# Splitting the negated maxima on GpSimd, and pacing scatters and gathers, in a convolution, attention and experts kernel

**Profiler page.** The page is one execution under the profiler, slowest core; times in us unless marked ns, Lnnn a source line. Parts: engine busy times, 40 slices in busy tenths (PEclk is TensorE's granted clock), DMA queues, the critical chain, the costliest instruction groups (busy, mean ns, idle before and its releaser), DMA issues. The chain is left out here.

```text
span 4685.1 us, 73722 instructions
## 1 busy us (share of the span) xinstructions
PE 3809.6 (81%) x21809; PEld 2017.7 (43%) x21809; DVE 3225.4 (69%) x6577; ACT 2175.2 (46%) x3800; POOL 1898.7 (41%) x2023
## 2 busy tenths in 40 slices
PE   2489888888888889888838993588888886999999
PEld 0222222222222222222216882355555554777777
DVE  8488777887777778777616665455555566877777
ACT  3236555665555556555626772122222223444444
POOL 1101222212232222132234553466555553777776
PEclk9679988998999899899978996799998898999999
DMA  2111101211221011121013331010000001000000
GB/s 92 27 27 27 35 23 24 36 28 36 36 36 35 19 30 32 31 36 36 11 34 113 104 104 41 18 28 27 25 26 26 27 21 31 25 22 22 22 22 23
DMA packets 98449, 166.15 MB, mean 35 GB/s; under 512 B 27904, under 2 KB 33288, under 8 KB 98072
## 3 DMA queue, kind: packets, MB, share of 16 engines
q1 hardware_dynamic: 81208, 129.14, 11.9%
q0 software_dynamic: 16384, 33.59, 2.6%
q10 hardware_dynamic: 576, 0.02, 0.0%
HBM read 89.70 MB, written 72.97 MB: 35 GB/s over the span
## 5 line engine op out<-in xcount | busy, mean ns | idle before, releaser
L1186 ACT ACTIVATE b_probs<-b_ps_s 128x512 f32<-128x512 f32 x2048 | 1174.1, 596 | 855.8 <-PE b_ps_s L1230 707.0
L983 DVE TENSOR_REDUCE b_maxes<-b_ps_m 128x1 f32<-128x1024 f32 x1024 | 1217.9, 1215 | 434.0 <-PE b_ps_m L1218 336.1
L1230 PE MATMUL b_ps_s<-b_qs,b_ks 99*128 99x512 bf16 x2048 | 813.8, 403 | 160.8 <-issue 69.4
L1218 PE MATMUL b_ps_m<-b_ks,b_qs 96*128 96x512 bf16 x2048 | 663.9, 408 | 120.6 <-DVE b_maxes L983 98.3
L1230 PEld LDWEIGHTS b_ps_s<-b_qs,b_ks 99*128 99x128 bf16 x2048 | 202.1, 99 | 994.4 <-ACT b_probs L1186 713.1
L1957 POOL TENSOR_TENSOR e_act_lo<-e_act,e_act_hi 128x512 fp32r<-128x512 f32 x384 | 523.5, 1363 | 239.2 <-DVE e_act_hi L1886 239.2
L1242 PE MATMUL b_ps_o<-b_probs,b_vs 128*32 128x512 f32 x4096 | 581.5, 641 | 23.4 <-ACT b_probs L1186 22.6
L2158 ACT ACTIVATE e_act<-e_ps_h,e_bias 128x512 f32<-128x512 f32 x384 | 264.4, 689 | 412.2 <-PE e_ps_h L2212 291.0
L2061 DVE TENSOR_TENSOR e_act<-e_act,e_ps_g 128x512 f32<-128x512 f32 x384 | 261.6, 681 | 146.1 <-ACT e_act L2158 146.1
L2745 DVE TENSOR_TENSOR d_inner<-d_ps_s,d_decay 128x512 f32<-128x512 f32 x256 | 169.2, 682 | 240.5 <-remote 119.0
L1218 PEld LDWEIGHTS b_ps_m<-b_ks,b_qs 96*128 96x128 bf16 x2048 | 191.7, 101 | 316.6 <-DVE b_maxes L983 188.4
(11 more groups left out here) (462 smaller groups left out, 7392.9 us busy)
## 6 DMA issues: line engine op xcount, KB each, us to landing
b_qs<-b_q_parts SPq DMA_DIRECT2D x96, 256.0 KB, 9.0
c_xin<-slots_in SPq DMA_DIRECT2D x71, 256.0 KB, 2.7
slots_out<-c_y_out SPq DMA_DIRECT2D x71, 256.0 KB, 2.0
b_q_parts<-b_qparts SPq DMA_DIRECT2D x16, 768.0 KB, 3.5
a_x<-in_x_dram SPq DMA_DIRECT2D x8, 1024.0 KB, 10.1
normalised_t<-d_xT SPq DMA_DIRECT2D x16, 512.0 KB
e_xb<-normalised_t SPq DMA_DIRECT2D x32, 256.0 KB, 2.8
out_dram<-e_total SPq DMA_DIRECT2D x32, 256.0 KB, 2.0
```

Of the source, the lines that this page charges most:

```text
L983: nc.vector.tensor_reduce(maxes[:, kv, u:u + 1], ps_m[:, u % 2], AX.X, ALU.max).then_inc(m_free, 1)
L1186: nc.scalar.activation(probs[:, s % PROBS, j * HALF:(j + 1) * HALF], ps_s[:, j % 2], ACT.Exp).then_inc(exp_done, 1)
L1218: last = nc.tensor.matmul(ps_m[:, u % 2, half * HALF:(half + 1) * HALF], qs[0:STACK, buffer, h * PX + qt * P:h * PX + qt * P + P], ks[0:ST ...
L1230: nc.tensor.matmul(ps_s[:, j % 2], ks[0:rows, parity, kv * PX + tt * P:kv * PX + tt * P + P], qs[0:rows, parity, h * PX + half * HALF:h * ...
```

**Starting point.**

| | before |
|---|---|
| median of 3 runs | 4683.3 us (4680.76 to 4685.93) |
| the profiled execution: its time, its span | 4686.94 us, 4685.1 us |
| TensorE, VectorE, ScalarE, GpSimd busy | 81%, 69%, 46%, 41% |
| 700 to 1900 us (attention): the same, busy us of 1200 | 1036.70, 921.74, 691.72, 316.19 |
| 2850 to 3850 us (decay): the same, busy us of 1000 | 727.04, 543.77, 243.52, 550.61 |
| granted clock of TensorE in these two | 0.92, 0.85 of full speed |
| scatters; gathers on GpSimd | 256, 247.2 us; 256, 246.8 us |

**Reference program.**

```python
x = x + L0_conv(gn(x))            # spiking gate, 16 x 128 x 32 x 32
x = x + L1_conv(gn(x))            # channel gate
t = to_tokens(x)                  # 16 images of 1024 tokens, 128 channels
t = t + L2_attn(ln(t))            # 8 heads of 16 channels, 2 key/value heads, softmax over 1024 keys
t = t + L2_ffn(ln(t))             # 8 experts, the best 2 of each token, SiLU-gated
t = t + L3_attn(ln(t))            # attention with a decay, causal, in complex phases
t = t + L3_ffn(ln(t))             # 8 experts, the best 2 of each token, GELU
return from_tokens(t)

def L2_attn(x):
    scores = einsum('bqkgd,btkd->bkgqt', q, kk) / sqrt(16)
    attn = softmax(scores, -1)
    return einsum('bkgqt,btkd->bqkgd', attn, v).reshape(b, s, 128) @ Wo
```

**Change tried.** The second and the third bf16 part of the negated maxima, and the rest between them, are formed by GpSimd; VectorE keeps the first part and the first rest, which it reads out of PSUM. On GpSimd the split of the second head comes after the normalisation for the routing, that of the first head of the next image after the normalisation for the image after next.

The 16 scatters of an image are no longer one run: two each are issued after steps 26 and 27 and at step 31, and one each in the first ten steps of the image after. Each of them waits for the first exponential of its step. In the decay stage the gathers were 6, 5 and 5 at the third chunk of parts 1, 2 and 3; now one or two belong to each of the twelve chunks of these parts, and they wait for that chunk's masked scores.

```diff
+            def split_maxima(m, kv):
+                g0 = 5 * (2 * m + kv)
+                wait_apart(pool, mp_step, g0 + 2, passed)
+                nc.gpsimd.tensor_copy(m_parts[:, 1, :], m_rest[:]).then_inc(mp_step, 1)
+                wait_apart(pool, mp_step, g0 + 3, passed)
+                nc.gpsimd.tensor_tensor(m_rest2[:], m_rest[:], m_parts[:, 1, :], ALU.subtract).then_inc(mp_step, 1)
+                wait_apart(pool, mp_step, g0 + 4, passed)
+                nc.gpsimd.tensor_copy(m_parts[:, 2, :], m_rest2[:]).then_inc(mp_step, 1)
...
+                def paced(m, i, s):
+                    if steps and s:
+                        wait_apart(pool, exp_done, GROUP * (STEPS * n + s) + 1, passed)
+                    scatter(m, i, i + 1)
...
+                for s in range(2 * TILES - SOON):          # SOON = 6
+                    if earlier_one:
+                        paced(n - 2, SOON + s, s)
+                    if prepare and s and s <= len(parts):
+                        dst, rows, k, half = parts[s - 1]
+                        part_three(dst, rows, n + 1, k, half)
                 if finish:
                     scales(n - 1, 1)
                     normalise(n - 1, 1)
+                if steps:
+                    split_maxima(n, 1)
+                if finish:
                     count_earlier(n - 1)
                     pick_places(n - 1)
+                    for i in range(SOON - 2):
+                        paced(n - 1, i, SLOTS_AT + 1 + i // 2)
                 if norm_ahead(n):
                     scales(n + 2, 0)
                     normalise(n + 2, 0)
+                if prepare:
+                    split_maxima(n + 1, 0)
                 if finish:
-                    scatter(n - 1)
+                    for i in range(SOON - 2, SOON):
+                        paced(n - 1, i, STEPS - 1)
...
                 dve.wait_ge(mp_step, g0 + 2)
                 dve.sem_inc(x_free, 1)
-                nc.vector.tensor_copy(m_parts[:, 1, :], m_rest[:]).then_inc(mp_step, 1)
-                dve.wait_ge(mp_step, g0 + 3)
-                nc.vector.tensor_tensor(m_rest2[:], m_rest[:], m_parts[:, 1, :], ALU.subtract).then_inc(mp_step, 1)
-                dve.wait_ge(mp_step, g0 + 4)
-                nc.vector.tensor_copy(m_parts[:, 2, :], m_rest2[:]).then_inc(mp_step, 1)
...
-        GATHER_PARTS = ((0, 6), (6, 11), (11, 16))
+        GATHERS_AT = {(1, 0): 2, (1, 1): 1, (1, 2): 2, (1, 3): 1, (2, 0): 1, (2, 1): 1, (2, 2): 2, (2, 3): 1,
+                      (3, 0): 1, (3, 1): 1, (3, 2): 2, (3, 3): 1}
...
                 for a, c, steps, nxt in slots(n):
-                    if c == 2 and a and gathers(n):
-                        gather(n + 2, a - 1)
+                    if a and gathers(n):
+                        first = sum(some for at, some in GATHERS_AT.items() if at < (a, c))
+                        if steps:
+                            wait_apart(pool, inner_done, 4 * (4 * n + a) + c + 1, passed)
+                        gather(n + 2, first, first + GATHERS_AT[a, c])
```

More of the change, by code:

```diff
@@ L591 @@
 SLOTS_AT = 25
+SOON = 6
 FINISH_FILLS = {"wo0": 7, "wo1": 8, "x20": 15, "x21": 16, "logits": 17, "rank": 22}
@@ L915, in pick_places, with scatter @@
                                         ).then_inc(picked_done, 1)
[L917 to L926, removed]
+            def scatter(m, first, last):
+                if first == 0:
+                    pool.wait_ge(slot_done, m + 1)
+                    wait_apart(pool, xn_done[1], 2 * (m + 1), passed)
+                for i in range(first, last):
+                    j = i % TILES
+                    nc.gpsimd.indirect_dma_start(
+                        out=slots_in, out_offset=bass.IndirectOffsetOnAxis(ap=slot[:, i:i + 1], axis=0),
+                        in_=xn[1][:, j * P:(j + 1) * P], in_offset=None).then_inc(scattered, 16)
             def body(n, parity):
                 finish, prepare, steps = parts_of(n)
+                earlier_one = finish and not (isinstance(n, int) and n < 2)
+                def paced(m, i, s):
+                    if steps and s:
+                        wait_apart(pool, exp_done, GROUP * (STEPS * n + s) + 1, passed)
+                    scatter(m, i, i + 1)
                 if isinstance(n, int) and n < 0:
@@ L932, in body @@
                     normalise(0, 0)
[L933 to L936, removed]
+                parts = [(dst, rows, k, half) for k, dst, rows in ((0, q_parts, P), (1, k_parts, KV * DK))
+                         for half in range(2)]
+                for s in range(2 * TILES - SOON):
[4 more added lines that the diff above has]
+                        part_three(dst, rows, n + 1, k, half)
                 if finish:
@@ L944, in body @@
                     normalise(n + 2, 0)
+                if prepare:
+                    split_maxima(n + 1, 0)
                 if finish:
-                    scatter(n - 1)
+                    for i in range(SOON - 2, SOON):
+                        paced(n - 1, i, STEPS - 1)
+                if isinstance(n, int) and n == IMAGES:
+                    scatter(n - 1, SOON, 2 * TILES)
             pool.wait_ge(const, 11)
@@ L2418, in decay_stage @@
         N_LOADS = 20
-        GATHER_PARTS = ((0, 6), (6, 11), (11, 16))
+        GATHERS_AT = {(1, 0): 2, (1, 1): 1, (1, 2): 2, (1, 3): 1, (2, 0): 1, (2, 1): 1, (2, 2): 2, (2, 3): 1,
+                      (3, 0): 1, (3, 1): 1, (3, 2): 2, (3, 3): 1}
+        assert sum(GATHERS_AT.values()) == 2 * TILES
         def positive(eng, s, value):
@@ L2516, in _, with gather @@
         def _(pool):
-            def gather(m, part):
-                if part == 0:
+            def gather(m, first, last):
+                if first == 0:
                     positive(pool, combined, 2 * m)
@@ L2524, in gather @@
                     wait_apart(pool, now_copied, 2 * m + 2, passed)
-                for i in range(*GATHER_PARTS[part]):
+                for i in range(first, last):
                     nc.gpsimd.indirect_dma_start(
@@ L2537, in made @@
                 pool.wait_ge(const, count[0])
-            for part in range(len(GATHER_PARTS)):
-                gather(0, part)
+            gather(0, 0, 2 * TILES)
             made(pool.memset(ones[:], 1.0))
```

**Predicted.** In attention no engine was taken as full: TensorE, VectorE and ScalarE hand on steps of about 3 us, and a laggard stops the others. Gains of 65, 23 and 20 us made 108, less a little for other waits: 4583 us, between 4500 and 4665.

**Outcome.** Faster: a run takes 5.7% less time than it did.

The kernel after took 4418.21 us (median of 8 runs) beside 4682.67 us for the kernel before: a ratio of 0.943, interval 0.9414 to 0.9447. That is 264 us faster; 100 us were forecast.

The account below looks back on a forecast made before the run.

Parts of the forecast that it names:

- the splits: Attention stage: moving three operations off VectorE removes two thirds of TensorE's 98.3 us wait for maxima buffers, 65 us.
- the scatters: End of an image in attention: spread out, they free the path of the maxima rows, 1.5 us times 15 images, 23 us.
- the gathers: Decay stage: one or two a slot shorten ScalarE's wait for the shift, 1 to 2 us an image, some 20 us.
- other waits: Whole kernel: they take over a little of the 108 us summed gain; no separate size given.
- one wait of 3.1 us: Attention, before the next image's first scores, after 16 scatters in a row; half, about 1.5 us, was to come back.
- the later start on GpSimd: Attention: split after the normalisation, 1.5 us together; rows needed several microseconds later, so most of it is hidden.
- The price on GpSimd: Attention: the three moved split operations were taken to cost 1.5 us together on GpSimd.
- The way to the slower side: Attention: split waits for GpSimd's normalisation, rows land late, 1.5 us on each of 32 splits, 4730 us; slower had chance 0.08.

**Why the prediction was right on the side and wrong on the size.**

The forecast was 4583 us, 100 us of gain: 65 us from the splits, 23 from the scatters and 20 from the gathers, less a little for other waits. The measured gain is 264 us, to 4418.21 us. The main cause is that the run of 16 scatters at the end of each image is gone: with these put back in one run, and nothing else, the kernel takes 4637.18 us, a ratio of 0.9837 to the kernel before, where the changed kernel has 0.9419; that is about 196 us of the gain.

**The scatters: the step that failed.** The prediction looked at one wait of 3.1 us before the first score of an image, put it down to maxima rows that were late on a path shared with the scatters, and took half of it back, 23 us in all. The row was misread. That wait stands at the end of the loop's body, which holds two images: the trace has TensorE's sequencer in the loop's branch there for 3.64 us, and such branches of 3.5 to 4.2 us occur four times in the kernel before and four times in the kernel after. The change never touched it. Nor were the maxima rows late: the last increment for their landing that the trace holds came 7.9 us before that score, and in the image before 6.3 us ahead of its first score. The real loss lay in the steps that follow: 11.8 us an image in steps 0 to 2, where scores were made and the engine that takes them was told 2 to 8 us later. Taking the three bare durations of steps 0 to 2 from several images would have shown it: in images 0 and 1 these steps lie before the first scatter and took 11.1 and 10.0 us; in images 2 to 12 they took 23 us in the mean.

**What causes it.** While GpSimd issues indirect transfers in a row, the other engines' signals come late. A semaphore's increment tells an engine that the work it waits for is done; the trace records when each arrives. In the attention stage of the kernel before, of 3462 increments of TensorE outside any scatter 0.3% stand more than 0.3 us behind the matmul that makes them; inside runs of 14 to 16 scatters, 63% of 314 do. (Records can be missing, and then the next one is taken, so the share is rough; the four scores in the kernel before whose exponentials started 2.2 to 7.9 us after they had ended show the delay without them.) ScalarE's increments, 46% of 151 in such runs, and VectorE's, 31% of 105, show it too. In the kernel after, 0.6% of 159 of TensorE's are late beside a scatter that stands alone. But pacing by steps did not part them all: three or four still follow each other at once, 42 times in attention (the two after step 26 and the two after step 27, for one), and beside such short rows 28% of 328 are still late, by up to 7 us.

With 14 additions on GpSimd in place of the run the kernel kept most of its speed (4460.05 us, 21 us above the kernel after by its ratio); with 14 transfers of 64-byte rows it was about as slow as with whole rows (4619.56 us, ratios 0.9855 and 0.9837). So it is neither an occupied GpSimd nor the bytes. Whether it is the rows, the transfers' own completion signals or GpSimd's writing of them was not separated.

**The splits: right mechanism, too large a size.** The prediction moved the three operations that form the second and third part of the maxima off VectorE because they were slow, 2.94 us in place of 0.71 at their fastest, beside GpSimd's normalisation. That holds: of 96, 87 were slow, with an operation of the normalisation beside them for at least 89% of their time, and the nine fast ones stood beside nothing, beside the issue of a scatter or beside the small power operation (128x8) of GpSimd. The first two operations of the split, which read PSUM, kept 0.27 and 0.28 us. The Trainium skill, "SBUF — State Buffer", section "Who interferes with whom", says that VectorE and GpSimd share one pair of ports to SBUF, as an exclusive lock, and that casts in a two-port mode and operations with two SBUF inputs can contend for it. The trace agrees in that just these three grew (0.21 to 0.28 us at their fastest, 0.84 to 1.15 in the median); it does not in the one split whose three operations ran inside the power operation, which reads SBUF for 1.67 us, and kept 0.21, 0.28 and 0.21 us. The forecast of 65 us was for the wait that would go, and that wait of TensorE for a buffer of maxima did fall by 54 us (98.3 to 44.7). What failed is the sentence that the later start on GpSimd is mostly hidden: TensorE now waits 29.6 us for the maxima rows, 0.3 us before. With the splits alone put back on VectorE the kernel took 4472.35 us, 37 us more by its ratio, not 65. The price on GpSimd, 1.5 us estimated for the three operations, was 0.98 of busy time, 1.3 with the waits between them.

**The gathers: right side, half the size, and mostly another mechanism.** 20 us were taken for ScalarE's wait for the shift of GpSimd's normalisation, held up behind a run of gathers. That wait fell by 11 us only (137.4 us in the decay stage before, 126.2 after). With the gathers alone put back in runs of 6, 5 and 5 the kernel took 4474.74 us, 39 us more by its ratio. So the side was right in part by luck. It is the same delay of signals as with the scatters: in the decay stage of the kernel before, 56% of 264 increments of TensorE stand more than 0.3 us late inside runs of five or six gathers, 3% of 663 outside; in the kernel after none of 28 does beside a gather that stands alone. In the decay stage, what fell most is ScalarE's wait of unknown releaser ("remote") for the outputs of the decay attention. In total, times and longest, in the decay stage of the kernel before, after, and with the gathers in runs:

```profile
ACT d_o_chan L2939 <- remote: 152.3, 21, 10.0
```

```profile
ACT d_o_chan L2971 <- remote: 39.9, 12, 3.4
```

```profile
ACT d_o_chan L2968 <- remote: 130.6, 19, 10.6
```

Not all of that is gain: the same engine's wait for these outputs that the profile puts down to the matmuls rose from 183.7 to 267.8 us, so that both together fell by 28 us only. The kernel after still has the delay: where a chunk's wait is already over, its gathers follow the last ones at once. They stand four in a row 43 times, and beside these 50% of 214 increments of TensorE are late. Here VectorE takes scores that ended at 3066.56 only at 3070.73, 4.2 us later:

```profile
3066.06 1.17 PE L3059 MATMUL d_ps_s<-d_q_chan,d_k_chan 32*128 32x128 f32 x32
3066.15 0.94 POOL L2556 DMA_INDIRECT d_y<-slots_out,d_slot_now  x1 [0.30 <-issue]
...
3067.40 0.94 POOL L2556 DMA_INDIRECT d_y<-slots_out,d_slot_now  x1 [0.30 <-issue]
...
3068.65 0.94 POOL L2556 DMA_INDIRECT d_y<-slots_out,d_slot_now  x1 [0.30 <-issue]
...
3070.73 1.29 DVE L2777 TENSOR_TENSOR d_inner<-d_ps_s,d_decay 128x512 f32<-128x512 f32 x2 [5.91 <-remote]
```

**The way to the slower side** that the prediction named was that the split waits for GpSimd's normalisation and its rows land late, 1.5 us on each of 32 splits. It happened in part (29.6 us of waiting for the maxima rows), and was outweighed.

**What to carry to other kernels.**

Part the indirect transfers that GpSimd issues, and do not issue 5 or 16 in a row while other engines exchange small pieces: here a run of 16 cost about 12 us an image, and beside single ones signals came no later than elsewhere. Look in the trace whether they are parted: here scatters that wait for steps still came three or four in a row, and beside those 28% of TensorE's signals were late. A wait for which the profile finds no work that ended just before ("remote"), or one whose producer ended microseconds before, is worth placing against what GpSimd issues at that moment. And before a stall is priced from one row, compare the same steps over several iterations, above all with one that lacks the suspect; a loop's branch looks like any other wait.

**What the runs showed that was not expected.**

Runs of 14 indirect transfers of 64-byte rows cost about as much as runs of 16 with 512-byte rows (ratios to the kernel before of 0.9855 and 0.9837). The delay sets in along the run: in the kernel before 29% of 126 of TensorE's signals came more than 0.3 us behind their work during the first five transfers of a run, and 86% of 188 behind them; four scores in turn were taken 2.2, 3.1, 4.4 and 7.9 us late. A loop's back branch holds TensorE for 3.5 to 4.2 us, ahead of images 5, 7, 9 and 11. In the kernel after, step 0 of these images takes 4.3 us, against 2.7 us in images 1 to 4, 6, 8, 10, 12 and 13. The granted clock was 0.53 of full speed behind the branch at image 7 (1109 to 1114 us), and 1.00 at image 6, which follows none (990 to 1000 us). Images 0 and 14 have 4.3 and 4.1 us without such a branch, for reasons not looked into.
